# Another order of jobs, tiles and weight pieces in the attention slots of a two-layer cross-attention kernel, and a second context buffer

## The chip, the core and the metric

The kernel runs on one core of a Trainium2 chip. The metric is the device time of one execution in microseconds (us). The kernel before takes 2200.16 us, the median of 3 runs (2199.08 to 2200.29). The profile is of one execution, which took 2199.08 us.

## What is computed

Two transformer layers on x (4 batches, 512 rows, 512 columns, float32), 16 heads of 32 columns. Cut to what matters:

```python
# layer 0
q, k, v = split(layernorm(x) @ w_qkv + b_qkv)
x = x + attention(q, k, v, mask_1x1xSxS2) @ w_ao + b_ao          # "self"
q = layernorm(x) @ w_q + b_q
k, v = split(context @ w_kv + b_kv)
x = x + attention(q, k, v, mask_Bx1xSxS2) @ w_co + b_co          # "cross"
x = x + gelu(layernorm(x) @ w1 + b1) @ w2 + b2                   # "mlp", 512 -> 2048 -> 512
# layer 1
q = layernorm(x) @ q_w + q_b
k, v = context @ k_w + k_b, context @ v_w + v_b
x = x + attention(q, k, v, key_mask) @ cproj_w + cproj_b         # "keys"
x = x + gelu(layernorm(x) @ fc_w + fc_b) @ proj_w + proj_b       # "mlp"

def attention(q, k, v, mask):
    scores = q @ k.T / sqrt(32)
    scores = scores * mask - 10000 * (1 - mask)
    return softmax(scores) @ v
```

## The kernel before

The work is cut into 20 units, one for each kind (self, cross, mlp, keys, mlp) and batch: units 0 to 3 are self, 4 to 7 cross, 8 to 11 mlp, 12 to 15 keys, 16 to 19 mlp. The attention units run in two chains, 0 to 7 and 12 to 15, each followed by its four mlp units. Every matrix product is made of three matmuls, of the high and low parts of both operands.

An attention unit has 16 slots, one for four heads (j = slot // 4) and 128 query rows (slot % 4). In each slot the engines do the same round, each in the order written in its `attention_slot`:

- TensorE: four score matmuls (L845), the products with v of the slot before the last (L860), and then four times a probability item of the last slot is transposed (L822), followed by a quarter of the slot's *job* (L718 to L720). Jobs are the 16 products with weight matrices that a unit needs: q and k (one for each group of heads), v and the output o (one for each 128 rows). `jobs_in` (L70) says which job stands in which slot. After the items come, where due, the transposes of the reciprocals (L830) and of *tiles* (L814).
- VectorE: where due the addition of an output job to the residual (L979); the mask multiply (L989); the first row minimum (L1011, L1005 in the keys units); then the low part of a tile (L962), the context's low part (L1031), its normalisation (L1025); then the other three row minima; at the end the statistics of a coming row tile (L955).
- ScalarE: the eviction of the last slot's job (L1161, L1166), the last two exponents of the slot before (L1180), the context's high part (L1198), weight pieces (L1206), and then copies of the transposed items (L1174) in turn with this slot's first two exponents; at the end the copy of the reciprocals (L1190) and the staging of a tile (L1145, or four passes L1149 for a row tile).
- GpSimd: high parts of tiles (L611), normalisation of a row tile (three instructions, the long one L603), spread of the reciprocals (L617), the bias of the residual (L624), low parts of weight pieces (L593).
- SyncE: the loads and stores, with waits on their buffers.

A tile is 128 rows of the next unit's input, transposed on TensorE: "l" rows of x, normalised, and for cross and keys also "e" rows of the context. `tiles_in` (L89) says in which slot it is turned: at the slot's end, or *amid*, between the items. `tile_turn`, the items and the reciprocals take turns in two PSUM banks, in the order that `Plan` writes down, and each waits until the bank's last content but one is copied out.

At the end of each group of heads the context of four heads is normalised in `ctx32`, one buffer of 128 x 512, and split into a high and a low part. Its group 0 is split in slot 8 (`CTX_AT`), since the output jobs of the unit before, in slots 4 to 7 (`OUT_AT`), still read the old parts; groups 1, 2 and 3 in slots 10, 14 and 2 of the next unit. Units 3, 7 and 15 also prepare the next set of weights: `highs_in` (L113) puts one piece each into slots 2 to 5 and two each into slots 9 to 12. In unit 7 and unit 15 slots 10 to 15 have no job; in units 0 and 12, which open a chain, slots 6 and 7 have none.

Of the kernel before, what the change touches and what calls it, by code (L numbers as in the profile page):

```python
# [32 lines left out]
OUT_AT = 4  # L33
CTX_AT = 8
# [54 lines left out]
def tiles_in(u, s):  # L89
# [10 lines left out]
    return None, ends.get(s, [])  # L100


def stats_in(u, s):

    if s + 2 < QUADS:
        amid, ends = tiles_in(u, s + 2)
        for tile in [amid] + ends:
            if tile and tile[0] == "l":
                return tile
    return None  # L110
# [21 lines left out]
class Plan:  # L132


    def __init__(self):
# [36 lines left out]
        for chain in CHAINS:  # L172
            job(("q", chain[0], 0), 0)
            job(("k", chain[0], 0), 1)
            for u in chain:
                for s in range(QUADS):
# [13 lines left out]
                    for key in ends:  # L190
                        tile(key)
# [47 lines left out]
def xattn_program(nc, ins, out):  # L239
# [53 lines left out]
    with ctx:  # L293
# [23 lines left out]
        ctx32 = sb("ctx32", [P, S])  # L317
        vec_rows = ctx32[0:vec_cols, 0:P]
# [137 lines left out]
        def _(sp):  # L456
# [125 lines left out]
        def _(pool):  # L582
# [59 lines left out]
            def attention_slot(u, s):  # L642
                n = u + 1
                amid, ends = tiles_in(u, s)
                for tile in tiles_in(u, s - 1)[1] if s else []:
                    tile_high(tile)
                for tile in [amid] + ends:
                    if tile and tile[0] == "l":
# [65 lines left out]
        def _(pe):  # L714
# [661 lines left out]
```

## Time and profile before

| | us |
|---|---|
| median of 3 runs | 2200.16 |
| profiled execution | 2199.08 |
| its span on the core | 2197.3 |
| TensorE matmul busy (share) | 2104.5 (96%) |
| VectorE busy | 1272.6 (58%) |
| ScalarE busy | 1497.3 (68%) |
| GpSimd busy | 685.9 (31%) |
| chain that ended last: TensorE, VectorE, ScalarE, GpSimd | 82%, 7%, 5%, 3% |

The granted clock over the span is 0.991 of the full 2.4 GHz; it stands either at that or at half of it. A matmul's end is modelled, so a busy TensorE need not be at its peak. In the lines, "psum<-ident,xin" is a tile's transpose, "probs<-probs,rowmin" an exponent, "pT<-psum" the copy of an item. In a windows row, after the stretch and its length, stand the busy times of PE (matmul), PEld, DVE, ACT and POOL with their instructions, then the granted clock, the DMA share and GB/s; units 7 and 15 are read there without their last slot. A wait in brackets is the idle time of the engine just before the instruction, and what ended it.

### The profile page before, as it was taken

Reading aid. Unit: us, or ns where it says so; the run is one execution under the profiler, and the core shown is the slowest. Engines: PE = TensorE matmul, PEld = TensorE weight load, DVE = VectorE, ACT = ScalarE, POOL = GpSimd, SP = SyncE. Lnnn points to the kernel's source line nnn. Section 1 sums busy time; section 2 is a strip of 40 time slices with the busy share of each in tenths; the row PEclk is TensorE's granted clock in tenths of the full one; section 3 lists DMA queues with packets and bytes.
Section 4 is the critical chain, followed back from the end, with each engine's and each line's share of the span. In section 5 each row is a group of like instructions: output and inputs, shape, how many; then the busy total and the mean of one; then the engine's idle time right before and its main releaser. Section 6 shows DMA issues by size and latency. Waiting matters only on the chain.

```text
span 2197.3 us, 43552 instructions
## 1 busy us (share of the span) xinstructions
PE 2104.5 (96%) x16769; PEld 1597.8 (73%) x16769; DVE 1272.6 (58%) x2401; ACT 1497.3 (68%) x3364; POOL 685.9 (31%) x633
## 2 busy tenths in 40 slices
PE   4999999989999999979999999999999989999999
PEld 3677677757767776758888887677777757888887
DVE  4888888887888888882323325454545453323322
ACT  4888888878888888883343325888888894424522
POOL 3322212152251405164342343140404152441420
PEclk9999999999999999989999999999999999999999
DMA  5001002021121102213222134010102022232121
GB/s 169 11 1 46 15 22 67 16 82 44 49 68 49 49 26 73 68 44 113 74 82 88 57 116 158 1 60 21 60 16 65 20 88 65 85 106 96 58 90 45
DMA packets 73716, 135.52 MB, mean 62 GB/s; under 512 B 8252, under 2 KB 8872, under 8 KB 73512
## 3 DMA queue, kind: packets, MB, share of 16 engines
q1 hardware_dynamic: 71784, 129.59, 18.3%
q10 hardware_dynamic: 1728, 3.15, 0.5%
q8 instruction: 136, 2.23, 0.4%
q14 instruction: 68, 0.56, 0.1%
HBM read 111.73 MB, written 20.97 MB: 60 GB/s over the span
## 4 chain that ended last, share of the span: by engine, by line
PE 82%; DVE 7%; ACT 5%; POOL 3%; issue 3%; DMA 0%; ACTq 0%; SPq 0%; POOLq 0%
PE psum L718 17%; PE psum L719 17%; PE psum L720 17%; PE psum L822 12%; PE psum L845 8%; PE psum L860 7%; DVE probs L989 3%; PE psum L814 2%; ACT xin L1149 2%; DVE probs L1011 2%; ACT probs L1180 1%; POOL xin L603 1%; ACT pT L1174 1%; PE psum L830 1%; DVE encT_lo L962 1%
## 5 line engine op out<-in xcount | busy, mean ns | idle before, releaser
L1180 ACT ACTIVATE probs<-probs,rowmin 128x512 f32<-128x512 f32 x768 | 551.2, 723 | 36.8 <-DVE rowmin L1011 34.0
L1174 ACT ACTIVATE pT<-psum 128x512 f32<-128x512 f32 x768 | 450.5, 595 | 131.5 <-PE psum L822 128.4
L822 PE MATMUL psum<-ident,probs 128*128 128x128 f32 x3072 | 471.3, 278 | 19.8 <-ACT pT L1174 16.4
L822 PEld LDWEIGHTS psum<-ident,probs 128*128 128x128 f32 x3072 | 365.0, 142 | 138.8 <-issue 60.9
L1011 DVE CUSTOM_DVE_ANT_0 probs<-probs,maskadd 128x512 f32<-128x512 f32 x512 | 378.7, 782 | 3.3
L989 DVE SCALAR_TENSOR_TENSOR probs<-psum,mask 128x2048 f32<-128x2048 f32 x128 | 293.1, 2290 | 140.6 <-PE psum L845 140.2
L1215 ACT ACTIVATE probs<-psum,vecs 128x512 f32<-128x512 f32 x128 | 88.9, 694 | 342.4 <-PE psum L720 342.4
L593 POOL TENSOR_TENSOR w_lo<-w_raw,w_hi 128x512 fp32r<-128x512 f32 x132 | 178.0, 1367 | 305.7 <-ACT w_hi L1206 295.0
L860 PEld LDWEIGHTS psum<-pT,v_sb 128*32 128x32 f32 x6144 | 158.5, 111 | 155.7 <-issue 85.5
L1038 DVE TENSOR_TENSOR hT_lo<-probs,hT_hi 128x512 fp32r<-128x512 f32 x128 | 94.6, 748 | 268.1 <-ACT hT_hi L1224 268.1
L979 DVE TENSOR_TENSOR res<-psum,res 128x512 f32<-128x512 f32 x112 | 77.1, 689 | 274.1 <-PE psum L720 273.7
L617 POOL COPY rspread<-rinv 128x512 f32<-128x512 f32 x48 | 40.7, 847 | 607.1 <-DVE rinv L1020 607.1
L845 PE MATMUL psum<-k,q 32*128 32x512 f32 x1536 | 223.4, 652 | 5.7 <-ACT k L1166 3.4
L1005 DVE CUSTOM_DVE_ANT_0 probs<-psum,maskadd 128x512 f32<-128x512 f32 x256 | 163.5, 683 | 111.2 <-PE psum L845 111.2
L860 PE MATMUL psum<-pT,v_sb 128*32 128x128 f32 x6144 | 210.8, 278 | 7.6 <-ACT pT L1174 7.4
L718 PE MATMUL psum<-w_hi,hT_hi 128*128 128x512 f32 x512 | 199.3, 389 | 0.0
L720 PE MATMUL psum<-w_hi,hT_lo 128*128 128x512 f32 x512 | 199.2, 389 | 0.0
L719 PE MATMUL psum<-w_lo,hT_hi 128*128 128x512 f32 x512 | 199.2, 389 | 0.0
L718 PE MATMUL psum<-encT_hi,w_hi 128*128 128x512 f32 x448 | 193.0, 431 | 6.1 <-DVE encT_lo L962 6.1
L1206 ACT ACTIVATE w_hi<-w_raw 128x512 fp32r<-128x512 f32 x208 | 124.4, 630 | 107.2 <-DMA w_raw<-in_L_xattn_w 28.7
L718 PE MATMUL psum<-yT_hi,w_hi 128*128 128x512 f32 x448 | 193.4, 432 | 0.0
L720 PE MATMUL psum<-encT_hi,w_lo 128*128 128x512 f32 x448 | 176.6, 394 | 0.0
(78 smaller groups left out, 3636.0 us busy)
## 6 DMA issues: line engine op xcount, KB each, us to landing
w_raw<-in_L_xattn_w SPq DMA_DIRECT2D x80, 256.0 KB, 3.0
resid<-res SPq DMA_DIRECT2D x64, 256.0 KB, 2.0
xin<-resid SPq DMA_DIRECT2D x64, 256.0 KB, 4.3
res<-resid SPq DMA_DIRECT2D x64, 256.0 KB, 3.9
w_raw<-in_L_xattn_proj_w SPq DMA_DIRECT2D x40, 256.0 KB, 2.8
w_raw<-in_L_xattn_fc_w SPq DMA_DIRECT2D x40, 256.0 KB, 4.1
xin<-in_ctx SPq DMA_DIRECT2D x32, 256.0 KB, 4.8
xin<-in_x SPq DMA_DIRECT2D x16, 256.0 KB, 4.4
```

What stands on the lines that cost most here:

```text
L593: nc.gpsimd.tensor_tensor(w_lo[:, slot, kt, :], w_raw[:, n % RAW, :], w_hi[:, slot, kt, :].bitcast(f32), ALU.subtract).then_inc(w_lo_done[ ...
L718: mm(dst, lhs[0], rhs[0], start=first, stop=False)
L719: mm(dst, lhs[0], rhs[1], start=False, stop=False)
L720: return mm(dst, lhs[1], rhs[0], start=False, stop=last)
L822: end = nc.tensor.transpose(dst[:, kt * P:(kt + 1) * P], probs[:, n % PROBS, kt * P:(kt + 1) * P], ident[:, :])
L845: mm(bank(SCORE + g), q32[h, j, qt * P:(qt + 1) * P], k32[h, j, :], start=True, stop=True)\
L860: end = mm(psum[HD * g:HD * (g + 1), AV, qt * P:(qt + 1) * P], v_sb[:, body % 2, kt, c:c + HD], pT[:, g, kt, :], start=kt == 0, stop=kt == ...
L989: nc.vector.scalar_tensor_tensor(out=probs[:, half:half + G, :], in0=psum[:, SCORE:SCORE + G, :], scalar=-SCALE, in1=mask[:, s % TT, :].un ...
L1005: nc.vector.tensor_tensor_reduce(out=probs[:, n % PROBS, :], in0=bank(SCORE + g), in1=maskadd[:, u % 2, :], scale=-SCALE, scalar=3.0e38, o ...
L1011: nc.vector.tensor_tensor_reduce(out=probs[:, n % PROBS, :], in0=probs[:, n % PROBS, :], in1=maskadd[:, s % TT, :], scale=1.0, scalar=3.0e ...
L1174: nc.scalar.activation(pT[:, n % G, :, :].rearrange("p k q -> p (k q)"), psum[:, TRANS + e % 2, :], ACT.Copy)\
L1180: nc.scalar.activation(probs[:, n % PROBS, :], probs[:, n % PROBS, :], ACT.Exp, bias=rowmin[:, c:c + 1], scale=-1.0, accum_out=rowsum[:, c ...
```

## The change

Jobs: an attention unit makes its q and k products of groups 1 to 3 in slots 0 to 5 and the outputs of the unit before in slots 6 to 9 (units 0 and 12: two v products each in slots 0 and 1, q and k in 2 to 7, none in 8 and 9). Tiles: one a slot, at its end; four row tiles in slots 6 to 9, or context tiles in 5 to 8 and row tiles in 9 to 12. GpSimd normalises a row tile in the slot before the one in which it is turned. Weight pieces: one a slot in 6 to 13. The context has two buffers, used by even and odd groups; groups 0, 1 and 2 are split in slots 10, 11 and 14, group 3 in slot 2 of the next unit. Loads and stores on SyncE follow.

```diff
-OUT_AT = 4
-CTX_AT = 8
+OUT_AT = 6
+CTX_AT = {2: -1, 10: 0, 11: 1, 14: 2}
 def jobs_in(u, s):
-    opens = u in OPENS
-    if s < 4:
...
-        return [("o", u - 1, s - OUT_AT)]
-    if s < 10:
-        return [[("k", u, 3)], [("q", u, 3)]][s - 8]
+    own = [("q", u, 1), ("k", u, 1), ("q", u, 2), ("k", u, 2), ("k", u, 3), ("q", u, 3)]
+    if u in OPENS:
+        if s < 2:
+            return [("v", u, 2 * s), ("v", u, 2 * s + 1)]
+        if s < 10:
+            return [own[s - 2]] if s < 8 else []
+    if s < OUT_AT:
+        return [own[s]]
+    if s < OUT_AT + TT:
+        return [("o", u - 1, s - OUT_AT)]
...
+def tile_in(u, s):
     n = u + 1
-    if KINDS[n // B] == "self":
-        return None, [("l", n, s - 6)] if 6 <= s < 10 else []
-    if KINDS[n // B] == "mlp":
-        return None, [("l", n, s - 10)] if 10 <= s < 14 else []
-    if s == 13:
-        return ("l", n, 3), []
-    ends = {8: [("e", n, 0)], 9: [("e", n, 1), ("e", n, 2)], 10: [("e", n, 3), ("l", n, 0)], 11: [("l", n, 1)],
-            12: [("l", n, 2)]}
+    if attends(n) and KINDS[n // B] != "self":
+        return ("e", n, s - 5) if 5 <= s < 9 else ("l", n, s - 9) if 9 <= s < 13 else None
+    return ("l", n, s - 6) if 6 <= s < 10 else None
...
 def highs_in(u, s):
...
-        if 9 <= s < 13:
-            slot, kt = (1, 2 * (s - 9)) if s < 11 else (0, 2 * (s - 11))
-            return [(n, slot, kt), (n, slot, kt + 1)]
+        if 6 <= s < 14:
+            return [(n, 1 - (s - 6) // KT, (s - 6) % KT)]
...
-        ctx32 = sb("ctx32", [P, S])
+        ctx32 = sb("ctx32", [P, 2, S])
... SyncE
-                    if 9 <= s < 11:
-                        load_tile(("l", n, s - 7))
-                if kind == "mlp":
-                    if 4 <= s < 8:
-                        load_tile(("l", n, s - 4))
+                    if 7 <= s < 9:
+                        load_tile(("l", n, s - 5))
-                if s == 10:
+                if s == 11:
                     for t in range(TT):
                         load_res(u, t)
... GpSimd
-                for tile in tiles_in(u, s - 1)[1] if s else []:
-                    tile_high(tile)
-                for tile in [amid] + ends:
-                    if tile and tile[0] == "l":
-                        normalise_tile(tile)
+                if tile_in(u, s - 1):
+                    tile_high(tile_in(u, s - 1))
+                if row_tile_in(u, s + 1):
+                    normalise_tile(row_tile_in(u, s + 1))
... VectorE
-                if s == 2 and not opens:
-                    context_low(base - 1)
-                if s in (10, 14):
-                    context_low(base + (s - 6) // TT)
+                if s in CTX_AT and not (opens and s == 2):
+                    context_low(base + CTX_AT[s])
                 if s % TT == 1 and not (opens and s == 1):
                     normalise(base + s // TT - 1)
-                if s == CTX_AT:
-                    context_low(base)
... ScalarE
-                if group:
-                    act.wait_ge(ctx_lo, group)
-                else:
-                    act.wait_ge(vec_turned, 1)
-                nc.scalar.activation(ctx32[:, :], psum[:, TRANS + e % 2, :], ACT.Copy).then_inc(t_free, 1)
+                if group >= 2:
+                    act.wait_ge(ctx_lo, group - 1)
+                nc.scalar.activation(ctx32[:, group % 2, :], psum[:, TRANS + e % 2, :], ACT.Copy).then_inc(t_free, 1)
```

How the instructions then stand, at three places. On VectorE in slot 8 of unit 1 (a self unit), before, from the mask multiply on:

```order
L989 SCALAR_TENSOR_TENSOR probs<-psum,mask 128x2048
L1020 RECIPROCAL rinv<-rowsum 128x16
L1011 ISA probs,rowmin<-probs,maskadd 128x512
L1011 ISA rowmin 128x1
L962 TENSOR_TENSOR encT_lo<-xin,encT_hi 128x4x128
L1031 SCALAR_TENSOR_TENSOR ctxT_lo<-ctx,vecs,ctxT_hi 128x512
L1011 ISA probs,rowmin<-probs,maskadd 128x512
```

and now:

```order
L964 SCALAR_TENSOR_TENSOR probs<-psum,mask 128x2048
L995 RECIPROCAL rinv<-rowsum 128x16
L986 ISA probs,rowmin<-probs,maskadd 128x512
L986 ISA rowmin 128x1
L937 TENSOR_TENSOR encT_lo<-xin,encT_hi 128x4x128
L986 ISA probs,rowmin<-probs,maskadd 128x512
```

The context's low part has left the place between the first and the second row minimum; the tile's low part stays there.

On ScalarE in slot 11 of unit 4 (a cross unit), before, from the last copy of slot 10 on (xin is the staged tile, v_sb an evicted job):

```order
L1174 ACTIVATE pT<-psum 128x512
L1145 ACTIVATE xin<-psum 128x512
L1149 ACTIVATE xin<-psum,vecs 128x128 x4
L1161 ACTIVATE v_sb<-psum 128x512
L1180 ACTIVATE probs,rowsum<-probs,rowmin 128x512 x2
L1174 ACTIVATE pT<-psum 128x512 x2
```

and now:

```order
L1142 ACTIVATE pT<-psum 128x512
L1117 ACTIVATE xin<-psum,vecs 128x128 x4
L1129 ACTIVATE v_sb<-psum 128x512
L1148 ACTIVATE probs,rowsum<-probs,rowmin 128x512 x2
L1164 ACTIVATE ctxT_hi<-ctx,vecs 128x512
L1142 ACTIVATE pT<-psum 128x512 x2
```

The context tile's staging has left, and the context's high part (group 1) has come, behind the two exponents and ahead of the copies.

On GpSimd in slots 9 and 10 of unit 3 (the last self unit, which prepares the cross weights), before, from the high part of the first context tile on (w_lo is a weight piece, xin the normalised tile):

```order
L611 CAST encT_hi<-xin 128x4x128
L593 TENSOR_TENSOR w_lo<-w_raw,w_hi 128x512 x2
L611 CAST encT_hi<-xin 128x4x128 x2
L599 TENSOR_SCALAR rstd<-moments 128x1
L601 TENSOR_TENSOR rstd<-rstd,minus_half 128x1
L603 TENSOR_SCALAR xin<-xin,moments,rstd 128x512
L593 TENSOR_TENSOR w_lo<-w_raw,w_hi 128x512 x2
```

and now, slots 7 and 8 and the start of slot 9:

```order
L593 CAST encT_hi<-xin 128x4x128
L575 TENSOR_TENSOR w_lo<-w_raw,w_hi 128x512
L593 CAST encT_hi<-xin 128x4x128
L581 TENSOR_SCALAR rstd<-moments 128x1
L583 TENSOR_TENSOR rstd<-rstd,minus_half 128x1
L585 TENSOR_SCALAR xin<-xin,moments,rstd 128x512
L599 COPY rspread<-rinv 128x512
L575 TENSOR_TENSOR w_lo<-w_raw,w_hi 128x512
L593 CAST encT_hi<-xin 128x4x128
```

A slot has one tile and one piece where it had two; the first row tile is normalised in slot 8, ahead of the spread of the reciprocals, and turned in slot 9.

## Rows read from the trace of the kernel before

**Rows 1.** Windows, units 0, 1, 3, 4, 7, 13, 15: stretch, length, busy times, clock, DMA.
```profile
38.22:156.74 118.52, 110.80 (x1037) 79.30 (x1037) 93.89 (x165) 96.91 (x227) 40.57 (x33) 0.99 0.11 35
156.74:270.49 113.75, 112.19 (x1122) 81.68 (x1121) 94.69 (x172) 97.25 (x229) 24.10 (x24) 1.00 0.08 29
384.23:513.48 129.25, 119.86 (x1138) 86.03 (x1137) 107.85 (x176) 105.44 (x245) 49.51 (x42) 0.96 0.16 51
513.48:631.59 118.11, 114.95 (x1137) 83.16 (x1136) 100.34 (x175) 99.07 (x232) 37.94 (x34) 1.00 0.15 50
867.90:978.49 110.59, 100.87 (x993) 70.94 (x992) 95.37 (x158) 93.94 (x221) 49.16 (x38) 0.92 0.21 66
...
1479.67:1595.32 115.65, 113.93 (x1137) 83.36 (x1136) 58.93 (x160) 98.49 (x233) 27.59 (x29) 1.00 0.12 38
1710.98:1816.67 105.69, 94.70 (x993) 67.16 (x992) 54.72 (x148) 94.54 (x225) 37.42 (x36) 0.98 0.19 58
```

**Rows 2.** Windows by unit.slot: 1.1, 1.6, 0.6-7, 1.8, 1.10, 4.10, 4.13, 13.13.
```profile
163.94:170.71 6.77, 6.77 (x70) 4.87 (x69) 5.42 (x10) 6.04 (x14) 0.00 (x0) 1.00 0.01 2
198.21:205.41 7.20, 7.20 (x74) 5.36 (x73) 7.09 (x15) 5.08 (x13) 0.00 (x0) 1.00 0.11 40
85.69:99.01 13.32, 9.72 (x122) 6.48 (x121) 12.52 (x26) 12.19 (x32) 6.55 (x5) 1.00 0.04 5
212.61:221.50 8.89, 7.83 (x78) 5.78 (x77) 7.97 (x15) 7.57 (x18) 4.43 (x5) 1.00 0.74 262
228.69:236.22 7.53, 7.04 (x70) 4.82 (x69) 6.50 (x13) 7.53 (x20) 0.61 (x1) 1.00 0.01 2
584.60:593.42 8.82, 7.82 (x78) 5.78 (x77) 7.48 (x15) 7.25 (x16) 4.11 (x6) 1.00 0.34 101
608.73:617.72 8.99, 7.61 (x74) 5.15 (x73) 7.63 (x14) 7.31 (x19) 4.90 (x7) 1.00 0.21 60
1572.41:1581.75 9.34, 7.62 (x74) 5.15 (x73) 4.51 (x11) 7.43 (x20) 5.11 (x6) 1.00 0.12 30
```

**Rows 3.** Windows by unit.slot: 3.2-5, 3.9-13, 7.10-14, 15.10-14.
```profile
398.19:425.77 27.58, 27.56 (x277) 19.96 (x276) 24.76 (x39) 24.82 (x58) 7.02 (x5) 1.00 0.03 11
...
447.27:499.46 52.19, 43.37 (x373) 30.61 (x372) 42.06 (x64) 40.44 (x95) 33.70 (x32) 0.90 0.22 71
936.96:978.49 41.53, 31.83 (x301) 20.85 (x300) 35.53 (x60) 35.55 (x86) 32.62 (x27) 0.79 0.17 52
1779.96:1816.67 36.71, 25.72 (x301) 17.09 (x300) 21.20 (x52) 35.40 (x88) 27.11 (x25) 0.95 0.21 60
```

**Rows 4.** Timeline, unit 1 slot 8: start, length, engine, instruction, idle before.
```profile
217.70 0.74 DVE L1031 SCALAR_TENSOR_TENSOR ctxT_lo<-ctx,vecs,ctxT_hi 128x512 fp32r<-128x512 f32 x1
...
218.36 1.09 DVE L1011 CUSTOM_DVE_ANT_0 probs<-probs,maskadd 128x512 f32<-128x512 f32 x1
...
219.50 0.72 ACT L1180 ACTIVATE probs<-probs,rowmin 128x512 f32<-128x512 f32 x1 [1.00 <-DVE rowmin L1011]
...
220.94 0.63 PE L814 MATMUL psum<-ident,xin 128*128 128x128 f32 x4 [1.06 <-ACT pT L1174]
...
221.60 1.50 ACT L1149 ACTIVATE xin<-psum,vecs 128x128 f32<-128x128 f32 x4 [0.32 <-PE psum L814]
```

**Rows 5.** Timeline, unit 4 slot 13, GpSimd and TensorE.
```profile
611.98 2.09 POOL L603 TENSOR_SCALAR xin<-xin,moments,rstd 128x512 f32<-128x512 f32 x1
...
614.12 0.33 PE L814 MATMUL psum<-ident,xin 128*128 128x128 f32 x1 [0.82 <-POOL xin L603]
```

**Rows 6.** Timeline, unit 3 slot 10, weight pieces beside tile passes.
```profile
461.72 3.15 POOL L593 TENSOR_TENSOR w_lo<-w_raw,w_hi 128x512 fp32r<-128x512 f32 x2
461.95 3.46 DVE L962 TENSOR_TENSOR encT_lo<-xin,encT_hi 128x512 fp32r<-128x512 f32 x2
```

**Rows 7.** Lines on VectorE: output additions and row statistics, busy and mean ns.
```profile
L979 DVE TENSOR_TENSOR res<-psum,res 128x512 f32<-128x512 f32 x112 | 77.1, 689 | 274.1 <-PE psum L720 273.7
L955 DVE BATCH_NORM_STATS2 stats<-xin 128x6 f32<-128x512 f32 x80 | 54.7, 684 | 5.7 <-DMA xin<-in_x 5.6
```

More of the change, by code:

```diff
@@ L86, in jobs_in, with row_tile_in @@
     return [[("v", n, 0)], [("v", n, 1)], [("v", n, 2)], [("k", n, 0)], [("q", n, 0)], [("v", n, 3)]][s - 10]
-def tiles_in(u, s):
+def tile_in(u, s):
     n = u + 1
-    if KINDS[n // B] == "self":
-        return None, [("l", n, s - 6)] if 6 <= s < 10 else []
-    if KINDS[n // B] == "mlp":
-        return None, [("l", n, s - 10)] if 10 <= s < 14 else []
-    if s == 13:
-        return ("l", n, 3), []
-    ends = {8: [("e", n, 0)], 9: [("e", n, 1), ("e", n, 2)], 10: [("e", n, 3), ("l", n, 0)], 11: [("l", n, 1)],
-            12: [("l", n, 2)]}
[L100 to L106, printed above, removed]
-        for tile in [amid] + ends:
-            if tile and tile[0] == "l":
-                return tile
-    return None
+    if attends(n) and KINDS[n // B] != "self":
+        return ("e", n, s - 5) if 5 <= s < 9 else ("l", n, s - 9) if 9 <= s < 13 else None
+    return ("l", n, s - 6) if 6 <= s < 10 else None
+def row_tile_in(u, s):
+    tile = tile_in(u, s)
+    return tile if tile and tile[0] == "l" else None
 def highs_in(u, s):
@@ L189, in __init__ @@
                         entry(("r", NG * body_of(u) + s // TT - 1))
-                    for key in ends:
-                        tile(key)
+                    if tile_in(u, s):
+                        tile(tile_in(u, s))
                     for i, key in enumerate(jobs_in(u, s)):
@@ L501, in attention_slot @@
                     load_out_bias(1)
-                if kind == "self" and 1 <= s < 5:
+                if kind in ("self", "mlp") and 1 <= s < 5:
                     load_tile(("l", n, s - 1))
@@ L887, in attention_slot @@
                     linear(u, s, g)
-                    if g == 1 and amid:
-                        tile_turn(amid)
                 if s % TT == 0 and not opening:
                     reciprocal_turn(NG * body_of(u) + s // TT - 1)
-                for tile in ends:
-                    tile_turn(tile)
+                if tile_in(u, s):
+                    tile_turn(tile_in(u, s))
             def turn_over(u):
@@ L1044, in attention_slot @@
                 base = NG * body_of(u)
-                amid, ends = tiles_in(u, s - 1) if s else (None, [])
-                if amid:
-                    tile_low(amid)
                 if not opens and OUT_AT < s <= OUT_AT + TT:
@@ L1054, in attention_slot @@
                 row_minimum(u, s, 0)
-                for tile in ends:
-                    tile_low(tile)
-                if s == 2 and not opens:
-                    context_low(base - 1)
-                if s in (10, 14):
-                    context_low(base + (s - 6) // TT)
+                if tile_in(u, s - 1):
+                    tile_low(tile_in(u, s - 1))
+                if s in CTX_AT and not (opens and s == 2):
+                    context_low(base + CTX_AT[s])
                 if s % TT == 1 and not (opens and s == 1):
                     normalise(base + s // TT - 1)
-                if s == CTX_AT:
-                    context_low(base)
                 for g in range(1, G):
                     row_minimum(u, s, g)
-                if stats_in(u, s):
-                    tile_stats(stats_in(u, s))
+                if row_tile_in(u, s + 2):
+                    tile_stats(row_tile_in(u, s + 2))
             def turn_over(u):
@@ L1229, in attention_slot @@
                 base = NG * body_of(u)
-                amid, ends = tiles_in(u, s)
                 if not opening:
@@ L1236, in attention_slot @@
                     exponent(G * quad - 1)
-                if s == CTX_AT:
-                    context_high(base)
-                if s % TT == 2 and s != 6 and not (u in OPENS and s == 2):
-                    context_high(base + s // TT - 1)
+                if s in CTX_AT and not (u in OPENS and s == 2):
+                    context_high(base + CTX_AT[s])
                 for piece in highs_in(u, s):
@@ L1245, in attention_slot @@
                     copy_item(G * (quad - 1) + 1)
-                if amid:
-                    stage(amid)
                 exponent(G * quad)
@@ L1255, in attention_slot @@
                     copy_reciprocals(base + s // TT - 1)
-                for tile in ends:
-                    stage(tile)
+                if tile_in(u, s):
+                    stage(tile_in(u, s))
             def turn_over(u):
```

23 lines of the change are left out of this document (4 added, 19 removed).

## The prediction

> **What bounds the kernel now.** I read the windows by unit first, then by slot, then the timeline of the worst slots, then the lines. A slot begins with its score matmuls (L845). A slot in which nothing goes wrong is 6.77 us long and TensorE is busy for all of it; with one tile turned as well it is 7.20 [rows 2]. So a turned tile costs 0.43, and the turn of the reciprocals, four transposes of the same shape, the same. That gives each unit a floor, set by TensorE alone. A self unit whose successor is self has 16 slots, 4 tiles and 4 reciprocals: 16 x 6.77 + 8 x 0.43 = 111.76. With eight tiles (the successor is cross or keys) it is 113.48. Measured are 113.75 for unit 1, 129.25 for unit 3, 118.11 for unit 4, 115.65 for unit 13 [rows 1]. The excess, 1.99, 15.77, 4.63 and 2.17, is waiting, and it is all that an edit of the order alone can win, since the 16 jobs, the tiles and the passes of a unit are the same in both kernels. Units 7 and 15 have no jobs in slots 10 to 14, yet need 41.53 and 36.71 us there [rows 3].
>
> The slots show what the waiting is for. Three kinds:
> - Unit 1, slot 8: 8.89 where 7.63 is the floor. The context pass on VectorE (0.74) stands between the first and the second row minimum; the second minimum (1.09) comes late, the exponent waited 1.00 for it, the copy of the fourth item follows, and the tile's transposes, which need that copy's bank, found TensorE idle for 1.06 [rows 4]. Unit 4's slot 10 (8.82) is the same with two tile passes and the context pass in that place.
> - Unit 1, slot 10: 7.53 for 6.77, ScalarE busy 7.53 of 7.53 [rows 2]: it is full with a tile's four passes, an eviction, two exponents and a context pass before the next copy.
> - Unit 4, slot 13: 8.99 for 7.20 [rows 2]. GpSimd normalises the row tile (2.09) in the slot in which TensorE turns it amid the items, and TensorE waits 0.82 for it, the later items with it [rows 5].
>
> **The change part by part.** Each TensorE job, tile, reciprocal turn and ScalarE or VectorE pass keeps its duration; only places change.
>
> Two context buffers, context passes at 10, 11, 14 and 2. In a self unit, slot 8 loses its context pass on both engines, the second minimum comes 0.74 less 0.08 of overlap = 0.66 earlier, and the tile's wait shrinks from 1.06 to 0.40. Slot 10 loses an eviction on ScalarE, since the job before it is now an output job, whose bank VectorE empties; the eviction is a pass like the exponent's 0.72 [rows 4], about all of the 0.76 excess; I keep 0.2. So 1.2 to 1.3 of the 1.99 go; I take 1.2 for each of units 0, 1 and 2: **3.6**. Bounds: slot 10 alone, 0.76 each, to all of it, 1.99 each: 2.3 to 6.0. The two emptied slots of unit 0 merely move from 6 and 7 to 8 and 9; cover is the same ScalarE work, cost nothing.
>
> One tile a slot, rows normalised a slot sooner. In units 4, 5 and 6 the doubled slots 9 and 10 and the amid tile of slot 13 go: of the 4.63, slot 10 holds 8.82 - 7.63 = 1.19 and slot 13 1.79 [rows 2], and the other 1.65 is spread over slots 8, 9, 12 and 14. New is slot 11: tile passes, eviction, two exponents and now a context pass ahead of the copy, the very queue of unit 1's slot 10, so I charge its 0.76 there. Slots 8 and 12, with the reciprocals and a tile, stay as they are (0.8 together), slots 9 and 10 keep 0.4. The excess becomes about 2.0, the saving 2.6 a unit: **7.8**. Bounds: slot 13 less the new 0.76 (1.03 each, 3.1) to all (13.9).
>
> Units 12, 13 and 14 have unmasked scores straight from PSUM and VectorE is half idle. Slot 13 (9.34 for 7.20) is 2.14 of the 2.17. It goes; slot 11 gets 0.76 and slot 12 an echo of 0.2: 1.2 each, **3.6** (bounds: two such queues, 0.65 each, to 2.17 each: 2.0 to 6.5).
>
> One weight piece a slot. Unit 3 now runs two pieces a slot in 9 to 12, beside two tiles: 52.19 us for slots 9 to 13, clock 0.90, so part of it at 1.2 GHz [rows 3]. After the change eight slots have one piece each. The cheap bound: slots 2 to 5 of that unit carry one piece each today and take 27.58 against a floor of 27.51 [rows 3], so nothing. The dear bound: beside a weight piece on GpSimd a two-tile pass of VectorE took 3.46 instead of 2 x 0.68, that is 1.05 more for each piece [rows 6]; 8 x 1.05 = 8.4, and a ScalarE pass of 0.72 in the four full slots 9 to 12, 2.9: 11.3 in all. Four of the eight slots are as full as unit 4's are, so I take 4. With the 2.1 of a cross unit the excess is 6.1 instead of 15.8: **9.7** (bounds 15.8 and 15.8 - 2.9 - 11.3 = 1.6).
> By the Trainium skill (SBUF — State Buffer, "SBUF: two separate sides") GpSimd and a VectorE pass with two SBUF inputs hold their shared port as an exclusive lock, so the loser waits out the whole instruction. The 1.05 more of [rows 6] agrees in kind, but is under the 3.15 / 2 = 1.58 of the piece; by the full lock the eight pieces would cost 12.6, the excess be 2.1 + 2.9 + 12.6 = 17.6, and unit 3 lose 1.8.
>
> Units 7 and 15. Four tiles move from slots 10 to 13 into 6 to 9 (+1.7), and half of the pieces too (+1.0 in unit 7, whose row minima read SBUF twice). The emptied slots 10 to 14 keep the exponents and copies. The nearest row is unit 0's slots 6 and 7, also without a job but with a tile: 13.32 for two, clock 1.00, ScalarE busy 12.19 [rows 2]. Less the tile that is 6.66 - 1.50 = 5.2 if ScalarE sets it (1.50 is four tile passes, [rows 4]). Add seven passes at 0.72 (four pieces, three contexts): 31.0 for five slots; at 6.66 each it is 38.3. For unit 7 I take 33.3, nearer the low end because ScalarE is what fills such slots: 41.53 - 33.3 - 2.7 = **5.5** (0.5 to 7.8) [rows 3]. For unit 15, with VectorE idle, 31.0: 36.71 - 31.0 - 1.7 = **4.0** (0 to 5).
>
> SyncE's queue: tile loads move up with their users. The tightest, the last two row tiles of a cross or keys successor, in slots 7 and 8, wait for the context tile whose buffer they take (turned in slot 5 or 6, split a slot later) and are first read by the statistics two slots on. The stores of outputs go from slots 5 to 8 to 7 to 10 and the residual loads behind them from 10 to 11; GpSimd reads those from slot 12. I cost all of them at nothing; what hides them is a slot of 7 us between issue and use. If that is gone, GpSimd waits in slot 12 with the spread ahead of it and nothing of TensorE's behind it until slot 0.
>
> Sum: 3.6 + 7.8 + 3.6 + 9.7 + 5.5 + 4.0 = 34.2. The profiled execution took 2199.08, 1.08 under the median 2200.16, which is 0.05%: 2199.08 - 34.2 = **2165**. Its span is 2197.3; the 1.8 around it and the mlp units aren't touched.
>
> **Rivals.** (A) All stalls go, TensorE sets every slot. Then the upper bounds hold: 6.0 + 13.9 + 6.5 + 15.8 + 7.8 + 5.0 = 55, 2144. For it: the floors are seen in many slots. Against: slot 8 and 12 stalls that nothing here removes, and a fuller slot 11.
> (B) The emptied slots 10 to 14 of units 7 and 15 run at 1.2 GHz throughout. Unit 0's two slots hold 9.72 of TensorE work, 4.43 each without the tile; doubled and times five that is 44 in each unit: the 5.5 turns into 41.5 - 44 - 2.7 = -5.2 and the 4.0 into -9.0, so 2189. For it: the clock of unit 7's slots is 0.79 already at 77% busy [rows 3]. Against: unit 0's slots were at 1.00 with 73% [rows 2].
> The Trainium skill (Perfetto Trace Analysis, "Matmul Optimizations") says that TensorE scales its power with utilization and wants back-to-back batches; the change makes the batches of these two units' ends thinner, and by that rule alone (B) is what happens; the 1.00 at 73% busy speaks against.
> (C) VectorE becomes the bound of the masked units, and the kernel is slower. Outputs are now added in slots 7 to 10, where the tile passes and the statistics fall too. A plain slot holds 5.42 of VectorE with one normalisation in it, a pass like the addition's 0.69, so 4.73 without; slot 10 gets an addition 0.69, a tile 0.68, statistics 0.68 and their short second step, and a context 0.74: 7.5 and more against 7.20 of TensorE [rows 2, 4, 7]. The next output job waits for the addition (one bank), behind the last statistics. The lag by my count is 0.4 a slot over slots 9 and 10, which slot 11 gives back; it decides once it passes about 2 us, for then slots run as unit 3's 9 to 13 do now: 52.19 against 5 x 6.77 + 8 x 0.43 = 37.3, 14.9 lost per unit. Units 4 to 6 would lose 10.3 each more than now, units 3 and 7 gain nothing: 34.2 - 9.7 - 5.5 - 7.8 - 31 = -20: 2219.
> (D) The wait moves only: each slot freed has its late exponent elsewhere. With the low bounds, 2.3 + 3.1 + 2.0 + 1.6 + 0.5 + 0 = 9.5: 2190.
>
> **How the numbers follow.** Forecast 0.72, with its own range 2153 to 2178; A 0.10; B 0.07; C 0.05; D 0.06. The range 2144 to 2189 reaches to A, B and most of D and leaves out C and the tails of each. Faster by over 0.2% (4.4 us, about what a measurement of this kernel tells from no change) is all but C and a corner of D: 0.92; within 0.2%: 0.03; slower 0.05.
>
> **What would show it.** Unit 1's slot 8 near 8.2 and its slot 10 near 7.0; units 4 to 6 near 115.5 with slot 13 at 6.8 and slot 11 longer than 7.20; unit 13 near 114.4; unit 3 near 119.6 with a clock of 1.00; unit 7's slots 10 to 14 at 33. Wrong, if units 4 to 6 stay at 118, if the wait of TensorE for the output additions appears in the waits, or if the clock of the emptied slots falls to 0.6.

## The result, and the profile after

The changed kernel takes 2172.4 us (median of 4 runs, 2170.93 to 2178.57); the kernel before, run beside it, 2200.22 (2199.08 to 2200.52). The ratio of the runs is 0.9883, 95% interval 0.9867 to 0.9899 (the two medians alone give 0.9874): faster by 27.8 us, where 35 were forecast. The profiled execution was the slowest of the four: it took 2178.57, with a span of 2176.8, 20.5 under the span of before.

Windows by unit, after: units 0, 1, 3, 4, 7, 12 and 15, those of 7 and 15 without their last slot, with the columns of [rows 1].

```profile
38.33:157.50 119.17, 112.14 (x1036) 80.06 (x1036) 93.25 (x165) 97.44 (x227) 37.20 (x32) 0.97 0.10 34
157.50:269.43 111.93, 111.93 (x1121) 81.71 (x1121) 94.58 (x172) 97.56 (x229) 24.10 (x24) 1.00 0.09 30
381.36:502.14 120.78, 115.35 (x1137) 83.33 (x1136) 108.55 (x176) 104.83 (x245) 49.31 (x42) 1.00 0.17 54
502.14:619.66 117.52, 114.39 (x1137) 83.54 (x1136) 100.47 (x175) 99.83 (x233) 38.44 (x34) 1.00 0.16 52
854.15:960.57 106.42, 96.02 (x993) 68.26 (x993) 99.61 (x158) 93.70 (x221) 47.43 (x38) 0.97 0.22 69
1348.73:1470.16 121.43, 115.20 (x1052) 82.45 (x1052) 55.00 (x154) 98.82 (x230) 31.82 (x32) 0.96 0.13 40
...
1697.89:1797.67 99.78, 92.94 (x994) 66.64 (x993) 52.82 (x148) 93.41 (x223) 37.01 (x36) 1.00 0.19 57
```

Subtracted from the same windows of before, term by term of the prediction (units 2, 5, 6, 13 and 14 by their own windows, not shown: 113.86 in unit 13). Unit 12 of before:

```profile
1364.98:1479.67 114.69, 110.34 (x1052) 80.11 (x1053) 54.72 (x153) 98.44 (x230) 32.15 (x32) 1.00 0.14 47
```

| units | saving forecast | saving measured |
|---|---|---|
| 0, 1, 2 | 1.2 each, 3.6 | -0.65, 1.82, 1.81: 3.0 |
| 3 | 9.7 | 8.5 |
| 4, 5, 6 | 2.6 each, 7.8 | 0.59, 1.04, 0.78: 2.4 |
| 7 | 5.5 | 4.2 |
| 12, 13, 14 | 1.2 each, 3.6 | -6.74, 1.79, 1.79: -3.2 |
| 15 | 4.0 | 5.9 |
| all the rest | 0 | -0.3 |
| sum | 34.2 | 20.5 |

Two terms are off by more than 2 us: units 4 to 6, and unit 12, which became slower. Both fell short of the forecast; all the others lie within 2 of it. Not all of the saving is waiting: TensorE's own busy time fell by 4.5, 4.9 and 1.8 in units 3, 7 and 15, whose clock rose from 0.96, 0.92 and 0.98 to 1.00, 0.97 and 1.00 ([rows 1] and the windows above).

What TensorE waits for, before and then after (matmul, by the data that it waited for: total us, times, longest).

```profile
PE psum L814 <- ACT pT L1174: 14.1, 17, 2.2
PE psum L814 <- POOL xin L603: 13.5, 11, 2.3
...
PE psum L860 <- ACT pT L1174: 7.4, 9, 1.7
```
```profile
PE psum L838 <- ACT pT L1142: 14.0, 13, 2.3
...
PE psum L792 <- ACT pT L1142: 8.3, 9, 1.3
...
PE psum L823 <- DVE rowmin L980: 5.0, 5, 2.9
```

The row of the normalised tile (POOL xin, 13.5) is gone, and the tile transposes (L814, now L792) wait 8.3 instead of 14.1 for the copy of the probabilities (pT). But the value products (L860, now L838) wait 14.0 for that copy, where they waited 7.4 in before. Of the 13.5 + 5.8 that were freed there, 6.6 came back at the value products, and 2.7 at scores that wait for a row minimum (5.0, in before 2.3; 2.9 of it is one wait in unit 12).

### The profile page after: what moved, and what is told of

The parts are those of the page before. It is cut to its first block, busy times and chain, and to the rows that moved or that the text cites. A ratio compares the mean times of both kernels' runs of the same rounds, so it can differ in the third digit from the quotient of the medians.

```text
span 2176.8 us, 43550 instructions
## 1 busy us (share of the span) xinstructions
PE 2095.5 (96%) x16769; PEld 1596.3 (73%) x16769; DVE 1273.8 (59%) x2401; ACT 1499.4 (69%) x3364; POOL 680.7 (31%) x633
## 4 chain that ended last, share of the span: by engine, by line
PE 84%; DVE 7%; ACT 5%; issue 3%; DMA 0%; POOL 0%; ACTq 0%; SPq 0%; DVEq 0%; POOLq 0%
PE psum L696 18%; PE psum L697 18%; PE psum L698 18%; PE psum L800 13%; PE psum L823 8%; PE psum L838 7%; DVE probs L986 3%; DVE probs L964 2%; PE psum L792 2%; ACT probs L1148 1%; ACT pT L1142 1%; ACT xin L1117 1%; PE psum L808 1%; DVE yT_lo L937 1%; DVE encT_lo L937 0%
## 5 line engine op out<-in xcount | busy, mean ns | idle before, releaser
L986 DVE CUSTOM_DVE_ANT_0 probs<-probs,maskadd 128x512 f32<-128x512 f32 x512 | 389.4, 802 | 3.3
L838 PEld LDWEIGHTS psum<-pT,v_sb 128*32 128x32 f32 x6144 | 157.2, 110 | 160.7 <-issue 87.6
L838 PE MATMUL psum<-pT,v_sb 128*32 128x128 f32 x6144 | 208.9, 277 | 14.3 <-ACT pT L1142 14.0
L697 PE MATMUL psum<-encT_lo,w_hi 128*128 128x512 f32 x448 | 176.6, 394 | 0.0
```

The source lines that it names most:

```text
L697: mm(dst, lhs[0], rhs[1], start=False, stop=False)
L838: end = mm(psum[HD * g:HD * (g + 1), AV, qt * P:(qt + 1) * P], v_sb[:, body % 2, kt, c:c + HD], pT[:, g, kt, :], start=kt == 0, stop=kt == ...
L986: nc.vector.tensor_tensor_reduce(out=probs[:, n % PROBS, :], in0=probs[:, n % PROBS, :], in1=maskadd[:, s % TT, :], scale=1.0, scalar=3.0e ...
```

## Where it came back: the slots

Windows by unit.slot, after: 1.8, 1.10, then unit 4's slots 10 to 14; the first two, 4.10 and 4.13 answer to [rows 2].

```profile
213.37:221.20 7.83, 7.83 (x78) 5.79 (x77) 7.73 (x15) 7.03 (x17) 4.37 (x5) 1.00 0.09 35
228.40:235.16 6.76, 6.76 (x69) 4.85 (x68) 6.19 (x13) 6.38 (x16) 0.62 (x1) 1.00 0.67 218
573.62:580.82 7.20, 7.20 (x73) 5.36 (x72) 7.13 (x15) 6.62 (x17) 3.47 (x4) 1.00 0.56 186
580.82:588.79 7.97, 7.48 (x73) 5.31 (x73) 7.78 (x15) 7.96 (x21) 4.52 (x4) 1.00 0.00 1
588.79:597.87 9.08, 7.83 (x77) 5.78 (x76) 6.99 (x11) 7.37 (x18) 3.24 (x3) 1.00 0.17 58
597.87:604.64 6.77, 6.77 (x70) 4.87 (x69) 5.45 (x5) 5.70 (x14) 5.01 (x4) 1.00 0.23 80
604.64:612.90 8.26, 7.02 (x70) 4.82 (x69) 8.23 (x14) 7.43 (x18) 3.29 (x3) 1.00 0.20 65
```

Unit 1's slot 8 fell from 8.89 to 7.83 and its slot 10 from 7.53 to 6.76, unit 4's slot 10 from 8.82 to 7.20 and its slot 13 from 8.99 to 6.77, unit 13's slot 13 from 9.34 to 6.77. Slot 11 rose from 7.20 to 7.97, the 0.77 that was charged (0.76). The two of unit 4 that the prediction had not charged are slot 12, 8.11 in before and now 9.08 (floor 7.63), and slot 14, 7.11 and now 8.26 (floor 6.77). The two in before:

```profile
600.62:608.73 8.11, 7.89 (x78) 5.71 (x77) 7.76 (x14) 7.83 (x20) 5.95 (x6) 1.00 0.20 65
617.72:624.83 7.11, 7.01 (x70) 4.83 (x69) 6.87 (x8) 6.63 (x16) 6.95 (x5) 1.00 0.25 76
```

Timeline of unit 4 in slot 12, after (start, length, engine, line, instruction, and in brackets the idle time before it and who ended it).

```profile
592.65 0.95 POOL L599 COPY rspread<-rinv 128x512 f32<-128x512 f32 x1 [1.56 <-DVE rinv L995]
593.56 1.71 POOL L606 TENSOR_TENSOR res<-res,obias 128x512 f32<-128x512 f32 x1
594.06 1.77 DVE L986 CUSTOM_DVE_ANT_0 probs<-probs,maskadd 128x512 f32<-128x512 f32 x1
...
595.87 0.72 ACT L1148 ACTIVATE probs<-probs,rowmin 128x512 f32<-128x512 f32 x1 [1.39 <-DVE rowmin L986]
...
597.32 0.63 PE L792 MATMUL psum<-ident,xin 128*128 128x128 f32 x4 [1.25 <-ACT pT L1142]
```

GpSimd has no normalisation left in slot 12, stands waiting for the reciprocal (1.56), spreads it and adds the output bias to the residual at once. That bias (1.71) runs beside the second row minimum of the slot on VectorE, which takes 1.77; the same pass took 0.68 where nothing was beside it. The exponent waits 1.39 for it, and TensorE idles 1.25 before the tile. In before the bias stretched a row minimum of this slot too, but the fourth (bias at 607.12, row minimum of 1.74 at 607.63), whose exponent comes only in the next slot. In slots 13 and 14, the same view, two biases follow:

```profile
600.12 2.54 POOL L606 TENSOR_TENSOR res<-res,obias 128x512 f32<-128x512 f32 x2
601.48 1.73 DVE L986 CUSTOM_DVE_ANT_0 probs<-probs,maskadd 128x512 f32<-128x512 f32 x1
...
605.47 0.72 ACT L1148 ACTIVATE probs<-probs,rowmin 128x512 f32<-128x512 f32 x1 [0.91 <-DVE rowmin L986]
...
606.91 1.08 PE L838 MATMUL psum<-pT,v_sb 128*32 128x128 f32 x32 [1.13 <-ACT pT L1142]
```

That GpSimd now runs ahead is the whole point: a first row minimum of 1.73 in slot 13 delays the second, for which the exponent waits 0.91, and the value products wait 1.13 for the copy behind it in slot 14.

Weight pieces do the same in unit 3. Its slot 10 after, VectorE and GpSimd, answering to [rows 6]:

```profile
460.00 1.68 POOL L575 TENSOR_TENSOR w_lo<-w_raw,w_hi 128x512 fp32r<-128x512 f32 x1
460.45 1.78 DVE L986 CUSTOM_DVE_ANT_0 probs<-probs,maskadd 128x512 f32<-128x512 f32 x1
```

In this slot of before the two pieces stretched tile passes; now the one stretches a row minimum, which the exponent waits for.

Unit 12 is another matter. Slots 6 and 7 of it, after, then the timeline of slot 6 up to the scores that open slot 7:

```profile
1394.36:1404.56 10.20, 7.28 (x74) 5.37 (x73) 3.22 (x9) 6.21 (x15) 0.61 (x1) 0.96 0.07 20
1404.56:1414.60 10.04, 10.04 (x73) 6.95 (x73) 3.92 (x11) 6.09 (x15) 0.62 (x1) 0.70 0.45 141
```
```profile
1401.34 0.61 POOL L593 CAST encT_hi<-xin 128x512 fp32r<-128x512 f32 x1 [9.60 <-PE psum L698]
1401.98 0.69 DVE L937 TENSOR_TENSOR encT_lo<-xin,encT_hi 128x512 fp32r<-128x512 f32 x1 [5.63 <-POOL encT_hi L593]
...
1404.56 2.09 PE L823 MATMUL psum<-k,q 32*128 32x512 f32 x8 [2.92 <-DVE rowmin L980]
```

Unit 12 opens an attention stage, so its own q and k products stand two slots later than elsewhere, the last k product (k3) in slot 6. The context tiles for unit 13 are turned from slot 5. GpSimd may write the first of them over the old context only when k3 has read that, waits 9.60, VectorE's pass stands behind it 5.63, and the next scores, which wait for a row minimum behind that, come 2.92 late. In this execution the granted clock fell after it: slot 7 at 0.70, part of it at 1.2 GHz, took 10.04 instead of 7.20. The unit's first slot was at a low clock as well (0.80): 8.34, in before 6.74. In unit 0, whose successor has no context tiles, nothing of the kind happens; TensorE's own busy time grew there by 1.34, at a clock of 0.97 (in before 0.99), and the 0.65 lost lie within that: its emptied slots 8 and 9 took 15.40 together at a clock of 0.89, and 14.15 at 1.00 in the profiles of experiments 1, 5 and 6 below.

## The experiments

Each is an edit of the changed kernel, unless said otherwise. The kernel before ran beside them at 2199.5 (first four) and 2197.86 (last four).

**1. The k products of an opening unit first**, so that k3 is made in slot 5.

```diff
     own = [("q", u, 1), ("k", u, 1), ("q", u, 2), ("k", u, 2), ("k", u, 3), ("q", u, 3)]
     if u in OPENS:
+        own = [("q", u, 1), ("k", u, 1), ("k", u, 2), ("k", u, 3), ("q", u, 2), ("q", u, 3)]
```

> The changed kernel, but units 0 and 12 make their k products first (k3 in slot 5 instead of slot 6). Theory: unit 12 lost 6.7 us in the profile because the first context tile is turned in slot 5 and its high part on GpSimd waits until the unit's own last k product, in slot 6, has read the buffer; VectorE waits behind it (5.63), and the clock falls. Then slots 6 and 7 of unit 12 go from 10.19 and 10.04 to about 7.2 each, unit 12 to about 115, and the whole comes to 2166 to 2172. Rival: the emptied slots or the chain's start bring the low clock, whatever k does; then slots 6 and 7 keep 9 to 10 and the time stays at 2171 to 2178.

Unit 12, slots 6 and 7:

```profile
1391.65:1398.85 7.20, 7.20 (x74) 5.36 (x73) 3.13 (x9) 6.15 (x14) 0.61 (x1) 1.00 0.14 39
1398.85:1406.05 7.20, 7.20 (x74) 5.36 (x73) 3.92 (x11) 6.16 (x14) 0.61 (x1) 1.00 0.40 94
```

Both slots are at the floor and the unit takes 114.0 instead of 121.43: 5.8 of that in the two slots, 1.6 in the first slot, which took 6.73 to 6.75 in this and five other experiments. The cause of the wait is shown. The median is 2170.96, ratio 0.9865 (0.985 to 0.9881), only 1.4 under the changed kernel, with intervals that overlap: the time alone doesn't show the gain. The wait of 3.0 in slot 6 stood in every profile of the changed kernel and of its edits without this one; the clock's fall behind it did not: slot 7 was 7.20 in three, 8.76 in one and 10.04 in two. So the 6.74 of the profiled execution is the dear end.

**2. The bias held back** until the slot's row minima are done, in units with a mask.

```diff
+                    if KINDS[u // B] != "keys":
+                        pool.wait_ge(rowmin_done, G * (QUADS * body_of(u) + s + 1))
```

> The changed kernel, but in the masked units GpSimd holds each residual bias of slots 12 to 15 until the slot's four row minima are done, so that it falls beside the mask multiply. Theory (the port): slot 12 of units 4 to 6 is 9.08 long and slot 14 7.97 because the bias, a GpSimd pass with two operands, now starts behind the spread without a normalisation before it and blocks the first row minima (1.77 and 1.73 instead of 0.68). Then slot 12 falls to about 8.0, slot 14 to 6.8, units 3 to 6 save 2 each, 2164 to 2170 in all. Rival (ScalarE): slot 12 is long because it has a row tile and the reciprocals, with four tile passes before; then it stays at 9 and only slot 14 may move.

Unit 4, slots 12 and 14; then GpSimd's bias in slot 12, and the next one with the mask multiply:

```profile
585.48:593.47 7.99, 7.83 (x78) 5.78 (x77) 5.89 (x11) 7.48 (x18) 2.29 (x3) 1.00 0.22 66
...
600.23:607.07 6.84, 6.84 (x70) 4.80 (x69) 6.08 (x12) 6.84 (x18) 1.28 (x1) 1.00 0.25 79
```
```profile
592.74 1.27 POOL L606 TENSOR_TENSOR res<-res,obias 128x512 f32<-128x512 f32 x1 [2.46 <-DVE rowmin L988]
...
600.90 1.28 POOL L606 TENSOR_TENSOR res<-res,obias 128x512 f32<-128x512 f32 x1 [5.14 <-DVE rowmin L988]
601.52 2.29 DVE L966 SCALAR_TENSOR_TENSOR probs<-psum,mask 128x2048 f32<-128x2048 f32 x1 [0.70 <-PE psum L825]
```

The bias waits 2.46 and takes 1.27 instead of 1.71. Here it does not fall beside the mask multiply, as was expected, but into the time in which VectorE stands waiting for the next scores (the next mask multiply begins at 594.75); the next bias, at 600.90, reaches into a mask multiply, which reads PSUM, and that keeps its 2.29. Slot 12 loses 1.09 and slot 14 1.42; units 4, 5 and 6 take 114.99, 114.93 and 114.92, and units 3 and 7 119.23 and 103.59. ScalarE's queue, the rival cause, was left as it was. The median is 2162.16, less than the 2164 to 2170 expected, ratio 0.9825 (0.9807 to 0.9843), clear of the changed kernel's interval. One added wait, and 10 us less.

**3. Rows normalised in their own slot again**, all else as changed (one run).

```diff
-                if row_tile_in(u, s + 1):
-                    normalise_tile(row_tile_in(u, s + 1))
+                if row_tile_in(u, s):
+                    normalise_tile(row_tile_in(u, s))
```

> The changed kernel, but GpSimd normalises a row tile in the slot in which it is turned, as before. Theory (the port): the normalisation of slot 12 again stands ahead of the spread and the bias, the bias moves behind the second row minimum, slot 12 of units 4 to 6 falls from 9.08 to about 8.1 as the old slot 12 had; other slots stay within 0.3, so the earlier normalisation by itself was worth nothing or cost about 1 us a unit. Rival: the earlier normalisation was worth what the old slot 13 waited (1.4 to 1.7 of TensorE idle); then the row tile slots 9 to 12 get 0.5 to 2 us longer each and units 4 to 6 and 13 go back to 118 and 115.6.

Unit 4, slots 12 and 14:

```profile
587.99:595.80 7.81, 7.81 (x77) 5.79 (x76) 6.52 (x10) 7.41 (x18) 5.94 (x6) 1.00 0.18 67
...
602.57:610.84 8.27, 7.04 (x70) 4.83 (x69) 8.24 (x14) 7.44 (x18) 3.30 (x3) 1.00 0.21 65
```

With the normalisation back in slot 12 the bias starts later, and the slot is 7.81; slot 14 stays. Slots 9 to 12 of unit 4 do not become longer, and the unit takes 116.25 instead of 117.52 (in unit 3, which has weight pieces, slot 8 grows by 1.08 and slot 10 shrinks by 0.90). So normalising a slot sooner earned nothing in the cross units and cost them 1.3 each: the 1.79 of slot 13 was won by taking the tile out from amid the items, to a slot's end. The time, 2173.14, is one run and tells nothing apart.

**4. The kernel before with the two context buffers and the new context slots alone** (one run).

```diff
-CTX_AT = 8
+CTX_AT = {2: -1, 10: 0, 11: 1, 14: 2}
...
-        ctx32 = sb("ctx32", [P, S])
+        ctx32 = sb("ctx32", [P, 2, S])
```

> The kernel before, with two context buffers and the context passes in slots 2, 10, 11 and 14 alone (jobs, tiles, pieces and normalisation as before). Theory: slot 8 of units 1 and 2 falls from 8.89 to about 7.8 by the place of the context pass, while slot 10 keeps its 7.53 (the eviction is still there), so 1.06 of the 1.82 that units 1 and 2 won; in units 4 to 6 slot 11 gains about 0.8 from the context pass behind the tile passes. The whole within 2196 to 2202. Rival: all 1.82 belong to the context buffers, slot 10 falls to 6.77 too.

Slots 1.8, 1.10 and 4.11:

```profile
210.12:217.94 7.82, 7.82 (x78) 5.79 (x77) 7.30 (x14) 7.02 (x17) 4.37 (x5) 1.00 0.73 251
225.15:232.66 7.51, 7.02 (x70) 4.82 (x69) 6.49 (x13) 7.51 (x20) 0.61 (x1) 1.00 0.01 2
588.12:595.70 7.58, 7.40 (x74) 5.30 (x73) 6.28 (x12) 6.68 (x16) 3.92 (x5) 1.00 0.18 67
```

Slot 8 is cured by the context's new place, slot 10 is not. Its cure is left to the new order of jobs, which puts there an output job whose bank VectorE empties: of the rest of the change, the earlier normalisation is worth 0.17 in that slot (6.94 in experiment 3), and the tiles of a self unit stand as before. Slot 11 pays 0.38 here, half of the 0.8 expected. At 2201.6 (before 2199.5) this part alone gains nothing.

**5. Two weight pieces a slot in 9 to 12 again** (one run).

```diff
-        if 6 <= s < 14:
-            return [(n, 1 - (s - 6) // KT, (s - 6) % KT)]
+        if 9 <= s < 13:
+            slot, kt = (1, 2 * (s - 9)) if s < 11 else (0, 2 * (s - 11))
+            return [(n, slot, kt), (n, slot, kt + 1)]
```

> The changed kernel, but units 3, 7 and 15 take two weight pieces a slot in slots 9 to 12, as before, instead of one in 6 to 13. Theory (the pieces themselves cost): unit 3 spent 15.8 us over its floor because two pieces a slot block VectorE's two-operand passes for 1.05 each and fill ScalarE; with the tiles now one a slot it still gets 4 to 8 us longer than the 120.8 of the changed kernel, unit 7 about 2 longer, unit 15, whose row minima read PSUM, within 1. Rival (the doubled tiles did it): unit 3 stays within 2 of 120.8.

Unit 3:

```profile
379.40:501.29 121.89, 115.19 (x1137) 83.47 (x1137) 109.02 (x176) 104.91 (x245) 49.97 (x42) 1.00 0.17 54
```

Unit 3 loses 1.1, where I had expected 4 to 8; units 7 and 15, by the same windows without their last slot, lose 0.9 and 1.9 (107.29, 101.68), most of the 1.9 at a lower clock (0.98). My theory of unit 3 fell: doubling the pieces alone brings back 1.1 of the 8.5 that the unit won. The other 7.4 belong to the rest of the change; that it is the single tile, and not the new places of the jobs or the clock, is likely but was not tested by itself (the contexts alone, experiment 4, gave the unit 0.3). Spreading the pieces is worth about 4 us in all three at most. The time, 2178.05, is one run.

**6. Weight pieces held back** like the bias in 2, in slots 6 to 13 of units with a mask.

```diff
+                    if s >= 6 and s < 14 and KINDS[u // B] != "keys":
+                        pool.wait_ge(rowmin_done, G * (QUADS * body_of(u) + s + 1))
```

> The changed kernel, but in units 3 and 7 GpSimd holds each weight piece of slots 6 to 13 until the slot's four row minima are done, so that it falls beside the next mask multiply. Theory (the port): unit 3's slots 10 and 11 (9.03 and 9.15) lose the 1.1 by which a piece stretches a row minimum, unit 3 falls from 120.8 to 118 or 119 and unit 7 by about 1; nothing else moves; 2168 to 2172. Rival (ScalarE full with pieces): unit 3 stays at 120 to 121.

Unit 3's slot 10 (9.03 in the changed kernel; slot 11 went from 9.16 to 8.09), then units 3 and 7 whole:

```profile
451.70:459.33 7.63, 7.39 (x73) 5.28 (x72) 7.56 (x15) 7.46 (x19) 4.74 (x5) 1.00 0.62 217
...
380.13:497.07 116.94, 114.71 (x1138) 83.30 (x1137) 101.22 (x176) 104.95 (x245) 46.26 (x42) 1.00 0.18 56
848.96:948.67 99.71, 92.88 (x993) 66.59 (x992) 91.09 (x157) 92.53 (x219) 43.50 (x38) 1.00 0.23 71
```

Unit 3 takes 116.94 instead of 120.78, unit 7 99.71 instead of 106.42; both beat the expectation (118 to 119, and about 1 less). In unit 7 a part is clock (0.97 and now 1.00, TensorE busy 3.1 less): the falls of the clock went together with the waits. The median is 2164.26, under the 2168 to 2172 expected, ratio 0.9843 (0.9824 to 0.9863).

**7. Contexts of groups 1 and 2 split in slots 14 and 15**, away from slot 11.

```diff
-CTX_AT = {2: -1, 10: 0, 11: 1, 14: 2}
+CTX_AT = {2: -1, 10: 0, 14: 1, 15: 2}
```

> The changed kernel, but the context of group 1 is split in slot 14 instead of 11 and that of group 2 in slot 15. Theory (the queue on ScalarE): slot 11 is 7.97 in units 4 to 6 and 7.57 in units 12 to 14 because the context pass stands behind a tile's four passes, an eviction and two exponents, ahead of the copies; without it slot 11 is 7.2 in both, slots 14 and 15 have no tile and stay, and the whole saves about 4 us. Rival: VectorE's bias-blocked slots 14 and 15 get longer by as much, no gain.

Slot 11 of unit 13 went from 7.57 to 7.20, that of unit 4 from 7.97 to 7.33:

```profile
577.38:584.71 7.33, 7.33 (x73) 5.31 (x72) 7.08 (x14) 7.22 (x20) 5.05 (x4) 1.00 0.04 15
```

That is the ScalarE queue charged in the prediction. The edit takes VectorE's part of the context pass out of the slot too, but in the slot as it was ScalarE is busy 7.96 of 7.97 and TensorE's wait in it, 0.49, is for the copy behind ScalarE's context pass. The median is 2168.69, ratio 0.9859 (0.9843 to 0.9876): 3.7 less, the size expected, though by the intervals it could also be nothing.

**8. The edits of 1, 2, 6 and 7 together.**

> The changed kernel with the four edits together: k products first in units 0 and 12, biases and weight pieces held until the row minima are done, contexts in 10, 14, 15 and 2. If the waits found are separate, the bias gives 10 (2162), the pieces 2, the contexts 4, the opening order 1 to 7: 2148 to 2156, against 2172 of the changed kernel. If one wait stands behind another, 2156 to 2162.

Units 4 and 13:

```profile
494.20:608.56 114.36, 114.06 (x1138) 83.52 (x1137) 95.28 (x175) 99.29 (x233) 36.06 (x33) 1.00 0.20 62
...
1437.51:1550.99 113.48, 113.48 (x1137) 83.65 (x1136) 59.36 (x160) 98.93 (x233) 27.25 (x29) 1.00 0.13 39
```

2148.52 (2144.57 to 2152.39), ratio 0.9769 (0.9749 to 0.979): the fastest of all, 24 under the changed kernel and 49 under the one before. Units 3 and 7 take 115.83 and 99.17. Unit 13 stands at its floor of 113.48, TensorE busy in all of it.

## Why the prediction was right, and where it was not

- **The floor and the method.** That each unit's excess over its floor is waiting that order alone can remove held, and durations stayed: the output addition 0.687 and the statistics 0.685 after [rows 7]. TensorE's did not in units 3, 7 and 15, where the clock rose with the change; the terms of these units include that without pricing it apart, and no run parts it from the waits. Experiment 8 ends near the 2144 of rival A, the case in which all stalls go: they could go, but this change didn't take them all.
- **Units 1 and 2, the contexts and slot 10.** Right in mechanism, a little more than forecast (1.8 for 1.2 each): 8.2 and 7.0 were named for the two slots, 7.83 and 6.76 came. Experiment 4 shows the first cause by itself; the second, the output job in slot 10, is what is then left.
- **Units 4 to 6, the step that failed.** "Slots 8 and 12, with the reciprocals and a tile, stay as they are" is wrong. The freed slots 10 and 13 and the 0.76 of slot 11 came as forecast. But I followed the normalisation to the slot to which it goes and not what is left behind on GpSimd's queue: the bias, which the sum does not name (of GpSimd in slot 12 the prediction says only that nothing of TensorE's stands behind it until slot 0), starts earlier, beside row minima that are needed sooner. It cost 0.97 in slot 12 and 1.15 in slot 14 of unit 4, and experiments 2 and 3 show it. 2.4 instead of 7.8.
- **Units 0 and 12, the other.** "The two emptied slots of unit 0 merely move ... cost nothing" holds only in part for unit 0: the pair took 13.32 in slots 6 and 7 [rows 2], and in slots 8 and 9 14.15 at the same clock of 1.00, where slot 8 also turns the reciprocals (0.43). For unit 12 it was not looked at. There the last k product moved behind the first context tile that overwrites what it reads: 3.0 us of wait, and up to 2.8 of clock after it; experiment 1. Another 1.6 is the low clock of the unit's first slot, which the change does not explain. The range of units 12 to 14 (2.0 to 6.5) had no loss in it.
- **Unit 3.** 119.6 named, 120.78 came, clock 1.00 as forecast. Experiments 5 and 6 bear out the cost of the single pieces: held away from the row minima they give 3.84 back, where the term had charged 4. Part of the 1.2 by which it fell short is again the bias (119.23 in experiment 2). What the prediction left unsaid is which half of the change won it: not the spreading of the pieces (1.1 of 8.5). And the price of a full lock, 12.6 for the eight pieces, took a piece at 1.58, which holds the piece's own wait for VectorE; alone a piece takes 1.27, and by the ends of the passes the two engines do take turns (below).
- **Units 7 and 15.** The slots answering to [rows 3], 7.10 to 14 and 15.10 to 14, after:

```profile
926.21:960.57 34.36, 24.97 (x285) 16.30 (x285) 33.70 (x53) 30.31 (x72) 14.35 (x10) 0.90 0.31 101
1768.59:1797.67 29.08, 22.24 (x286) 14.59 (x285) 16.76 (x47) 28.97 (x71) 11.30 (x10) 1.00 0.40 119
```

  34.36 for the 33.3 forecast, 29.08 for 31.0 (the upper bound of 5 for unit 15 stands there without a working; 5.9 came). In unit 15 ScalarE is busy 28.97 of 29.08, as the low end had it; in unit 7 it is VectorE that fills them (33.70). Of these two units, rival B's clock touched unit 7 alone in this profile (0.90, two stretches at the low level, in before 0.79); unit 7's reason, that ScalarE is what fills such slots, was wrong.
- **Rivals.** C, a wait for the output additions, has no row among TensorE's waits. D, waits that only move, is what units 4 to 6 did in part.
- **The sum.** The terms add to 20.5 between the profiled executions and the medians differ by 27.8. Of these 7.3 the kernel before holds 1.1, its profiled execution lying that much under its median. The profiled execution of the changed kernel is the slowest of four, at a clock of 0.995 over its span where the other three had 0.997 or 0.998. Against other profiles of the same slots, the low clock cost it 1.6 and 2.8 in slots 0 and 7 of unit 12 and 1.25 in slots 8 and 9 of unit 0, 5.7 in all of the 6.2 by which it lies over its median; the rest stays open. The total came out nearer to the forecast than its terms did: within the range, but with units 12 to 14 losing where a gain was forecast and unit 15 giving 1.9 more than its term.

## What to carry to other kernels

When an instruction is moved away from an in-order queue, list what stood behind it there: that now runs sooner, and the question is what it will run beside. A pass whose result nobody needs soon is not free; hold it to the place where it disturbs least. And a claim checked in one opening unit has to be checked again in the other, since its successor may overwrite other buffers.

## What the runs showed of the hardware

A VectorE row minimum with both operands in SBUF took 0.68 alone and up to 1.78 beside a GpSimd pass with two operands, which itself took 1.7 instead of 1.27 where a pass of VectorE was already running. The ends of the passes show that the two take turns: in the changed kernel all 74 row minima and low parts with two operands in SBUF that began during a bias or a weight piece ended 0.55 to 0.58 after it (in slot 12 above, 595.83 after 595.27), and all 63 biases and pieces that began during such a pass ended 1.12 to 1.16 after that. Beside the long pass of a normalisation (2.09) they do not: 46 such passes of VectorE began and ended within one, in 0.65 to 0.95. A mask multiply, which reads PSUM, kept its 2.29 beside a bias or a piece, and these their 1.27 to 1.30 (experiments 2 and 6). And a wait of 3 us can be followed by more: behind it in unit 12 three of six profiles show a stretch at the low clock level that added 1.6 or 2.8, the other three none; why is not shown.
